# Where the splits of six weight matrices, a recurrence's exponents and a tanh's scaling are done in a decoder block on one core

## The chip, the cores and the metric

One core of a Trainium2 chip runs the whole block. The metric is the device time of one execution in microseconds, as the median of several runs. Engines are named as in the code: TensorE (`pe`), VectorE (`dve`), ScalarE (`act`), GpSimd (`pool`) and SyncE (`sp`, which here only issues DMAs).

## The reference

Four sequences (batches) of 512 tokens with 512 features, all in fp32. Each stage adds to its input and ends in a layer norm:

```
x = layernorm(x + recurrence(x))
    k, v, r = three mixed and projected inputs; per channel over the 512 tokens:
      m' = max(m + td, k);  num = exp(m+td-m')*num + exp(k-m')*v;  den likewise
      out = (exp(m-mo)*num + exp(k+tf-mo)*v) / (exp(m-mo)*den + exp(k+tf-mo)),  mo = max(m, k+tf)
    result = (sigmoid(r) * out) @ Wo
x = layernorm(x + (1-g)*x + g*A)
    sim = similarities of ctx (512 x 512) ; keep the 153 largest of each row
    A = (S + S^T)/2,  S = sigmoid(sim) * kept
x = layernorm(x + ffn(x))
    attention with 16 heads of 128 and rotary positions, then 4 experts (best 2 per token), both behind a layer norm
```

## The kernel before

**Opening.** `for j in range(PRODUCTS)` runs over 48 products: 4 batches x 3 projections (k, v, r) x 4 chunks of 128 channels. Every engine has its own queue, written out by hand, with the same index `j`: TensorE projects (`project`), ScalarE copies the product out (`product_out`) and prepares the mix of product j+8 (`mix_products`), GpSimd adds the mix (`mix`), SyncE stores it (`store_product`). Woven into this loop are batch 0's recurrence (`EXPS_AT`), the early splits of weights, the similarities, and, for j = 40 and 43, batch 0's output product and the transposes of its matrix A. One chunk of the recurrence (chunk `q`) is: SyncE loads k, v, r (`load_chain`), VectorE scans the running maximum and forms two exponents (`exponents`), ScalarE splits each into its negative and positive part with two `Relu`s and takes `Exp` of all four (2048 columns), GpSimd multiplies (`ev_products`), VectorE scans denominators and numerators (`sums`), GpSimd combines (`sum_products`), VectorE divides (`inverse`, `gated`). All of these share one tile, `wkv`, which the loads `load_tail` (x and sim of the batch) overwrite once `gated` of chunk 3 is done. Between these steps VectorE finds the 153rd largest of each row by rounds of eight (`search`: `max`, then `match_replace`; 80 rounds for batch 0).

**Batches.** For each batch `b` and each group `g` of 4 heads, TensorE projects q and k of two heads (`project_qk`), takes the scores of head 0 (`scores`), projects V for the group (`values`), transposes the probabilities and weighs V (`transpose_probs`, `weigh_values`), and ends with the output projection. ScalarE copies q and k with the halves of their rows swapped (`swapped`), GpSimd multiplies them by the sines (`sines`), VectorE by the cosines, and adds (`cosines`, `rotated`). VectorE takes the maxima, ScalarE the `Exp` (`exps`), VectorE normalises (`normalise`), ScalarE copies V and the transposed probabilities out (`pt_out`) and the weighed values (`ot_out`); GpSimd forms the remainders (`head_lo`). In batches 0 to 2 the group also carries chunk `g` of the next batch's recurrence, and of that batch's threshold search: rounds on VectorE for two row tiles, and for the other two a bisection in 32 steps, in which ScalarE counts (`count`: two `Sign` passes) and VectorE decides (`decide`). `counts(b, g)` lists the places.

**Tail.** Behind the groups of a batch come the layer norm, the gate, the experts (`expert_in`, `Gelu`, `hidden_lo`, `expert_out`), and for the next batch `half_tanh`, `adjacency` and `symmetric`, which make x2 out of similarities and thresholds.

**Weights.** Every fp32 weight matrix is used as two parts, `wh` (ScalarE's rounded copy, `weight_hi`) and `wl` (GpSimd's remainder, `weight_lo`), so a product is three matmuls (L1354 to L1356). Each of the 24 matrices (4 per group: V, q, k, output; 8 for the experts) is loaded and split once, in batch 0, and stored split for later batches (`store_split`). Six of them (`AHEAD`) are split already in the opening, in steps of five products, with their loads and stores in ScalarE's own DMA queue (`ahead`), and fetched back in batch 0; four more (group 0's) are split late in the opening (`SPLITS_AT`). In batch 0, matrix `n0+hh-1` is split behind head `hh` of a group with `n0 = 4*g + 4`, unless it is in `AHEAD`.

## Time and profile before

| | us |
|---|---|
| median of 3 runs | 1943.32 (1943.07 to 1946.87) |
| the profiled execution | 1946.54 |
| its span, first to last instruction | 1944.7 |
| TensorE busy (matmuls) | 1804.2 |
| VectorE busy | 1303.1 |
| ScalarE busy | 993.0 |
| GpSimd busy | 693.8 |
| mean granted clock of TensorE | 0.969 |

Times in the profile count from the span's start. The opening reaches to about 244 us, where the first head's projection begins; the groups of batch 0 reach to about 578. PE is TensorE, DVE is VectorE, ACT is ScalarE, POOL is GpSimd, SPq is SyncE's DMA queue. A granted clock of 1.00 is 2.4 GHz, 0.50 is 1.2 GHz.

### The profile page before, as it was taken

How to read it: one execution, taken by the hardware profiler on the slowest of the kernel's cores; microseconds unless marked ns; L12 is line 12 of the kernel's file. 1: busy time of each engine (PE TensorE's matmuls, PEld its weight loads, DVE VectorE, ACT ScalarE, POOL GpSimd, SP SyncE). 2: the span in 40 equal slices, each digit the busy share in tenths (PEclk: the TensorE clock that was granted, in tenths of full speed). 3: DMA queues.
4: the chain of work that ended last, by engine and by line, in shares of the span. 5: the costliest groups of instructions: out<-in, count | busy, mean ns of one | idle time of the engine just before them, and what ended most of it. 6: DMA issues, size and time to landing. Idle time of an engine off the chain costs nothing.

```text
span 1944.7 us, 22078 instructions
## 1 busy us (share of the span) xinstructions
PE 1804.2 (93%) x7392; PEld 1292.9 (66%) x7392; DVE 1303.1 (67%) x2643; ACT 993.0 (51%) x2030; POOL 693.8 (36%) x465
## 2 busy tenths in 40 slices
PE   8898978998989899999999999999999999999797
PEld 3343456776666776777767876677758877777576
DVE  7898867777677668778775587877865344434412
ACT  5565265666653446656643465665632354444221
POOL 4678233436463523333322223324312222222122
PEclk9998998998998999999998999999999999999899
DMA  8665553135373744233253633323333442332340
GB/s 306 258 238 205 227 189 129 66 142 188 110 297 123 267 173 152 103 146 133 101 217 141 222 109 146 130 103 146 149 154 135 168 151 87 130 130 87 130 173 22
DMA packets 37841, 305.64 MB, mean 157 GB/s; under 512 B 4560, under 2 KB 4944, under 8 KB 20064
## 3 DMA queue, kind: packets, MB, share of 16 engines
q1 hardware_dynamic: 35136, 285.31, 39.3%
q10 hardware_dynamic: 2592, 18.93, 2.6%
q8 instruction: 58, 0.95, 0.2%
q14 instruction: 55, 0.45, 0.1%
HBM read 229.77 MB, written 74.45 MB: 156 GB/s over the span
## 4 chain that ended last, share of the span: by engine, by line
PE 59%; DVE 15%; ACT 9%; POOL 6%; DVEq 5%; DMA 3%; issue 3%; ACTq 1%; POOLq 0%; SPq 0%
PE ps L1354 12%; PE ps L1356 12%; PE ps L1355 12%; PE ps L1399 7%; PE ps L1431 5%; POOL sh L537 3%; DVE qk L944 2%; PE ps L1335 2%; PE ps L1496 2%; PE ps L1346 2%; DMA ws<-in_wset 1%; DVE PrPT L968 1%; ACT signs L701 1%; DVE wkv L1053 1%; POOL w L547 1%
## 5 line engine op out<-in xcount | busy, mean ns | idle before, releaser
L1354 PE MATMUL ps<-xh,w 128*128 128x512 f32 x768 | 304.0, 396 | 6.5 <-ACT rc L855 2.7
L1356 PE MATMUL ps<-xh,w 128*128 128x512 f32 x768 | 299.5, 390 | 0.0
L1355 PE MATMUL ps<-xl,w 128*128 128x512 f32 x768 | 299.2, 390 | 0.0
L537 POOL TENSOR_TENSOR sh<-sh,rope 128x512 f32<-128x512 f32 x128 | 191.0, 1494 | 277.6 <-ACT sh L737 231.7
L1399 PE MATMUL ps<-qk 128*128 128x128 f32 (+3 forms) x512 | 177.9, 468 | 21.8 <-DVE qk L944 21.8
L701 ACT ACTIVATE signs<-tk,cand,sgn 128x512 bf16<-128x512 f32 x186 | 150.5, 814 | 87.6 <-DVE cand L999 73.6
L1431 PE MATMUL ps<-PrPT,Vg 128*128 128x512 f32 (+3 forms) x512 | 162.5, 462 | 29.4 <-ACT PrPT L750 26.7
L1354 PE MATMUL ps<-w,oh 128*128 128x512 f32 x448 | 185.4, 414 | 3.4 <-POOL ol L558 3.4
L553 POOL TENSOR_TENSOR ol<-of,oh 128x512 fp32r<-128x512 f32 x64 | 82.9, 1296 | 290.1 <-ACT oh L762 290.1
L746 ACT ACTIVATE PrPT<-ps,nmax 128x128 f32<-128x128 f32 (+3 forms) x256 | 132.6, 526 | 98.6 <-DVE nmax L960 97.7
L1355 PE MATMUL ps<-w,oh 128*128 128x512 f32 x448 | 179.1, 400 | 0.0
L1356 PE MATMUL ps<-w,ol 128*128 128x512 f32 x448 | 178.7, 399 | 0.0
L1354 PEld LDWEIGHTS ps<-xh,w 128*128 128x128 f32 x768 | 144.2, 188 | 51.6 <-issue 10.1
L558 POOL TENSOR_TENSOR ol<-of,oh 128x512 fp32r<-128x512 f32 x64 | 82.7, 1293 | 252.8 <-ACT oh L871 252.7
L735 ACT ACTIVATE sh<-ps,vec 64x512 f32<-64x512 f32 x128 | 87.8, 686 | 162.7 <-PE ps L1356 152.2
L960 DVE TENSOR_REDUCE nmax<-ps 128x1 f32<-128x128 f32 (+3 forms) x256 | 113.9, 485 | 77.7 <-PE ps L1401 73.5
L1356 PEld LDWEIGHTS ps<-xh,w 128*128 128x128 f32 x768 | 144.1, 188 | 31.0
L1355 PEld LDWEIGHTS ps<-xl,w 128*128 128x128 f32 x768 | 144.4, 188 | 28.4
L1431 PEld LDWEIGHTS ps<-PrPT,Vg 128*128 128x128 f32 x512 | 86.5, 200 | 94.6 <-issue 51.4
L109 DVE MAX8 m<-tk 128x8 f32<-128x512 f32 x200 | 137.5, 688 | 7.0 <-ACT simst L662 1.6
L944 DVE TENSOR_TENSOR qk<-rc,sh 128x512 f32<-128x512 f32 x128 | 106.1, 829 | 49.1 <-POOL sh L537 46.7
L111 DVE MATCH_REPLACE8 tk<-m,tk 128x512 f32<-128x512 f32 x200 | 135.3, 676 | 0.6 <-issue 0.6
(188 smaller groups left out, 3663.9 us busy)
## 6 DMA issues: line engine op xcount, KB each, us to landing
w<-w_scratch SPq DMA_DIRECT2D x78, 2048.0 KB, 8.0
w_scratch<-w SPq DMA_DIRECT2D x18, 2048.0 KB, 10.3
ws<-in_wset SPq DMA_DIRECT2D x36, 512.0 KB, 5.6
kvr_scratch<-h SPq DMA_DIRECT2D x48, 256.0 KB, 4.7
w_scratch<-w ACTq DMA_DIRECT2D x6, 2048.0 KB, 7.5
wkv<-kvr_scratch SPq DMA_DIRECT2D x16, 768.0 KB, 4.4
qk<-in_wset ACTq DMA_DIRECT2D x10, 512.0 KB, 11.0
sim_scratch<-simst SPq DMA_DIRECT2D x4, 1024.0 KB, 8.8
```

The source lines that it names most:

```text
L109: v.max(m8[:, t, :], tk[:, t, :])
L111: v.match_replace(tk[:, t, :], m8[:, t, :], tk[:, t, :], NEG)
L537: tt(sh[:, a, :], sh[:, a, :], rope[:, 1, :], ALU.mult).then_inc(s_rs, 1)
L701: ins = A(signs[:, t - 2, :], tk[:, t, :], ACT.Sign, bias=cand[:, t:t + 1].bitcast(F32), scale=sgn[:, t:t + 1], accum_out=cnt[:, t:t + 1])
L746: A(Pr[t], s_tile(t), ACT.Exp, bias=nmax[:, t:t + 1], accum_out=rsum[:, t:t + 1]).then_inc(s_P, 1)
L944: v.tensor_tensor(qk[:, hh % 2, a, :], rc[:, a, :], sh[:, a, :], ALU.add).then_inc(s_rope, 1)
L960: v.tensor_reduce(nmax[:, t:t + 1], s_tile(t), AX.X, ALU.max, negate=True).then_inc(s_nm, 1)
L1354: mm(dst, ah, bh, start=start, stop=False, skip_group_check=True)
L1355: mm(dst, ah, bl, start=False, stop=False, skip_group_check=True)
L1356: ins = mm(dst, al, bh, start=False, stop=stop, skip_group_check=True)
L1399: mm(dst, q[:, t * P:(t + 1) * P], k[:, 0:(t + 1) * P], start=True, stop=False, skip_group_check=True)
L1431: ins = mm(ps[:, PV, j * P:T], Vg[:, j, hh * P:(hh + 1) * P], PT[j], start=(i == 0), stop=(i == 3), skip_group_check=True)
```

## The change

It changes where several steps stand, and on which engine:

- The recurrence's exponents get their negative parts on VectorE (two `tensor_scalar`s with `min`, over 1024 columns each, behind a drain); ScalarE's two `Relu`s, its drain and the factor of `Exp` go, and `exponentials` is one `Exp`.
- Opening: the exponentials of chunks 0 to 2 come one product later; VectorE's rounds are 33 in front, then 3, 5 and 3 per chunk (3 and 5 in the last), where they were 30, then 3, 4 and 4.
- `AHEAD` holds V and q of groups 1, 2 and 3 (matrices 4, 5, 8, 9, 12, 13), where it was 4 to 9. So 6 and 7 are split within batch 0, and 12 and 13 are not. `LOADED` follows.
- Matrix 3 (output of group 0) is split behind head 0 of group 0, where it was split ahead of the group.
- `decide` for "start" stands ahead of the rotations of head 0, and for "keys" ahead of the recurrence's exponents; the places of the 32 steps in batch 0 are 9, 8, 8 and 7 per group, where they were 10, 9, 7 and 6.
- `(tanh + 1) * gamma` becomes four `Identity` passes with scale and bias on ScalarE (`scaled_tanh`), where VectorE had four `tensor_scalar`s: directly behind `half_tanh` in the opening, behind the copy of `combT` in the tails.

```diff
--- before.py
+++ after.py
@@ -50,7 +50,7 @@
 
 PRODUCTS = B * 3 * C
 
-EXPS_AT = (12, 19, 26, 33)
+EXPS_AT = (13, 20, 27, 33)
 SPLITS_AT = {29: (0,), 30: (1,), 32: (2,), 34: (3,), 44: (4,), 45: (5,)}
 MIXER_OUT_AT, ADJACENCY_AT = 40, 43
 
@@ -66,10 +66,10 @@
     if b + 1 == B:
         return ()
     if b == 0:
-        return (("start", "keys", "scored0", "weighed0", "weighed1", "weighed2", "scored3", "again", "weighed3", "out"),
-                ("start", "keys", "scored0", "weighed0", "weighed1", "weighed2", "scored3", "again", "out"),
-                ("start", "keys", "queries", "scored0", "scored3", "again", "out"),
-                ("start", "keys", "scored0", "scored3", "again", "out"))[g]
+        return (("start", "keys", "scored0", "weighed0", "weighed1", "weighed2", "scored3", "again", "out"),
+                ("start", "keys", "scored0", "weighed1", "weighed2", "scored3", "again", "out"),
+                ("start", "keys", "scored0", "weighed1", "weighed2", "scored3", "again", "out"),
+                ("start", "keys", "scored0", "weighed0", "scored3", "again", "out"))[g]
     return ("start", "weighed0", "weighed1", "weighed2", "weighed3", "out")
 
 
@@ -123,9 +123,9 @@
     return 4 * st + ((2, 0, 1, 3)[i] if st == 0 else i)
 
 
-AHEAD = tuple(range(4, 10))
+AHEAD = (4, 5, 8, 9, 12, 13)
 ORDER = AHEAD + tuple(n for n in range(MATS) if n not in AHEAD)
-LOADED = (2, 2, 1, 1)
+LOADED = (3, 3, 0, 0)
 FIRST = len(AHEAD) + 4
 
 
@@ -573,7 +573,6 @@
                 if j == 43:
                     root(("x1", 0))
             root(("x2", 0))
-            weight_lo(3)
             pool.wait_ge(s_const, 96)
             pool.sem_inc(s_Os, 2)
             for b in range(B):
@@ -591,7 +590,7 @@
                     both_sines(1)
                     if more:
                         ev_products(4 * b + 4 + g)
-                    if b == 0 and g > 0 and n0 - 1 not in AHEAD:
+                    if b == 0 and n0 - 1 not in AHEAD:
                         weight_lo(n0 - 1)
                     head_lo(4 * G, 0)
                     both_sines(2)
@@ -670,21 +669,19 @@
                 else:
                     A(stage[:, j % 4, :], ps[:, product_bank(j), :], ACT.Tanh, scale=0.5).then_inc(s_kev, 1)
 
-            def negative_part(q):
+            def exponentials(q):
                 act.wait_ge(s_dg, q + 1)
-                A(ee[:, 2:4, :], ee[:, 0:2, :], ACT.Relu, scale=-1.0)
-
-            def positive_part(q):
-                A(ee[:, 0:2, :], ee[:, 0:2, :], ACT.Relu)
-
-            def exponentials(q):
-                act.drain()
-                A(ee[:, :, :], ee[:, :, :], ACT.Exp, scale=-1.0).then_inc(s_e, 1)
+                A(ee[:, :, :], ee[:, :, :], ACT.Exp).then_inc(s_e, 1)
 
             def half_tanh(k):
                 act.wait_ge(s_sx, 16 * k + 16)
                 for t in range(TC):
-                    A(tx[:, t, :], sx[:, t, :], ACT.Tanh, scale=0.5).then_inc(s_xth, 1)
+                    A(tx[:, t, :], sx[:, t, :], ACT.Tanh, scale=0.5)
+
+            def scaled_tanh():
+                act.drain()
+                for t in range(TC):
+                    A(tx[:, t, :], tx[:, t, :], ACT.Identity, bias=gam[:, 0:1], scale=gam[:, 0:1]).then_inc(s_xth, 1)
 
             done = [0] * B
 
@@ -788,12 +785,10 @@
                     if j % 12 == 8:
                         sim_out(1 + j // 12, (2, 3))
                 if j in EXPS_AT:
-                    q = EXPS_AT.index(j)
-                    negative_part(q)
-                    positive_part(q)
-                    exponentials(q)
+                    exponentials(EXPS_AT.index(j))
                 if j == 39:
                     half_tanh(0)
+                    scaled_tanh()
                 if j % 5 == 1 and j // 5 < len(AHEAD):
                     weight_hi(AHEAD[j // 5])
                 if j % 5 == 4 and j // 5 < len(AHEAD):
@@ -802,7 +797,6 @@
                     weight_hi(u // 2, (u % 2,))
             act.wait_ge(s_const, 96)
             normed(0, 0, "ln1w", "ln1b")
-            weight_hi(3)
             for b in range(B):
                 more = b + 1 < B
                 for g in range(NG):
@@ -830,17 +824,13 @@
                             for t in range(TC):
                                 act.wait_ge(s_V, 4 * G + 4 + t + 1)
                                 nc.scalar.copy(Vg[:, t, :], ps[:, PJ + t, :]).then_inc(s_Ve, 1)
-                                if more and t == 0:
-                                    negative_part(4 * b + 4 + g)
-                                if more and t == 1:
-                                    positive_part(4 * b + 4 + g)
                                 if more and t == 2:
                                     exponentials(4 * b + 4 + g)
                         if 1 <= hh < 3:
                             swapped(G, g, hh + 1, 0)
                             swapped(G, g, hh + 1, 1)
                         pt_out(n)
-                        if b == 0 and (g > 0 or hh > 0) and n0 + hh - 1 not in AHEAD:
+                        if b == 0 and n0 + hh - 1 not in AHEAD:
                             weight_hi(n0 + hh - 1)
                         if f"weighed{hh}" in at:
                             count(b + 1)
@@ -861,6 +851,8 @@
                     half_tanh(b + 1)
                 act.wait_ge(s_cTp, b + 1)
                 nc.scalar.copy(combT[:, :], ps[0:E, SB, :]).then_inc(s_cTe, 1)
+                if more:
+                    scaled_tanh()
                 for e in range(E):
                     for i in range(C):
                         act.wait_ge(s_hs, 16 * b + 4 * e + i + 3)
@@ -1039,7 +1031,10 @@
                 v.scalar_tensor_tensor(ee[:, 0, :], kvr[:, 0, :], vec[:, COL["first"] + c:COL["first"] + c + 1],
                                        Mx[:, 0:T], ALU.add, ALU.subtract)
                 v.scalar_tensor_tensor(ee[:, 1, :], Mx[:, 0:T], td[:, c:c + 1], kvr[:, 0, :], ALU.add,
-                                       ALU.subtract).then_inc(s_dg, 1)
+                                       ALU.subtract)
+                v.drain()
+                v.tensor_scalar(ee[:, 2:4, :], ee[:, 0:2, :], 0.0, None, ALU.min)
+                v.tensor_scalar(ee[:, 0:2, :], ee[:, 0:2, :], -1.0, 0.0, ALU.mult, ALU.min).then_inc(s_dg, 1)
 
             def sums(q, between=0):
                 dve.wait_ge(s_e, q + 1)
@@ -1068,11 +1063,9 @@
                     v.tensor_tensor(x1[:, t, :], ps[:, bank + t, :], x1[:, t, :], ALU.add)
 
             def adjacency(k):
+                v.drain()
                 for t in range(TC):
                     dve.wait_ge(s_xth, 4 * k + t + 1)
-                    v.tensor_scalar(tx[:, t, :], tx[:, t, :], 1.0, gam[:, 0:1], ALU.add, ALU.mult)
-                v.drain()
-                for t in range(TC):
                     v.scalar_tensor_tensor(sx[:, t, :], sx[:, t, :], thr[:, t:t + 1], tx[:, t, :], ALU.is_ge,
                                            ALU.mult).then_inc(s_xA, 1)
                 v.drain()
@@ -1113,7 +1106,7 @@
             dve.sem_inc(s_ye, 4)
             dve.sem_inc(s_hs, 4)
             dve.wait_ge(s_sev, 6)
-            search(0, 30)
+            search(0, 33)
             dve.wait_ge(s_const, 96)
             v.tensor_copy(causal[:, :], xf[:, 0, 0:P])
             v.tensor_copy(identr[:, :], ident[:, :]).then_inc(s_pre, 1)
@@ -1124,10 +1117,11 @@
                 exponents(c)
                 search(0, 3)
                 sums(c)
-                search(0, 4)
+                search(0, 5)
                 inverse(c)
                 gated(c)
-                search(0, 4)
+                if c < C - 1:
+                    search(0, 3)
             search(0, ROUNDS * TC - searched[0])
             threshold(0)
             residual(0, PJ)
@@ -1148,16 +1142,16 @@
                     if g == 0 and b > 0:
                         moments(h)
                     search(k, START)
+                    if "start" in at:
+                        decide(k)
                     rotate(G, g, 0, 0)
                     rotate(G, g, 0, 1)
-                    if "start" in at:
+                    if "keys" in at:
                         decide(k)
                     if more:
                         exponents(4 * k + g)
                     rotate(G, g, 1, 0)
                     rotate(G, g, 1, 1)
-                    if "keys" in at:
-                        decide(k)
                     for hh in range(GH):
                         n = 4 * G + hh
                         maxima(n)
```

## Rows read from the trace of the kernel before

**Rows 1.** The page, busy us, share of the span and instructions of each engine.
```profile
PE 1804.2 (93%) x7392; PEld 1292.9 (66%) x7392; DVE 1303.1 (67%) x2643; ACT 993.0 (51%) x2030; POOL 693.8 (36%) x465
```

**Rows 2.** Timeline of TensorE, opening: start, us, what, [idle before <-releaser].
```profile
95.43 3.78 PE L1320 MATMUL ps<-PrPT 128*128 128x512 f32 x4 [9.60 <-ACT PrPT L653]
...
200.90 13.90 PE L1346 MATMUL ps<-qk,x 128*128 128x512 f32 x32
...
240.69 1.91 PE L1373 MATMUL ps<-ident,xn 128*128 128x128 f32 x16
```

**Rows 3.** Timeline of TensorE, groups 0 to 3 of batch 0, then batch 1.
```profile
263.35 0.80 PE L1399 MATMUL ps<-qk 128*128 128x128 f32 x2 [6.17 <-DVE qk L944]
...
282.02 2.40 PE L1431 MATMUL ps<-PrPT,Vg 128*128 128x512 f32 x8 [1.87 <-ACT PrPT L750]
...
363.91 2.40 PE L1431 MATMUL ps<-PrPT,Vg 128*128 128x512 f32 x8 [2.35 <-ACT PrPT L750]
...
441.46 4.04 PE L1431 MATMUL ps<-PrPT,Vg 128*128 128x512 f32 x8 [3.43 <-ACT PrPT L750]
...
469.48 1.11 PE L1416 MATMUL ps<-ident,PrPT 128*128 128x128 f32 x4 [3.07 <-DVE PrPT L968]
...
523.47 4.00 PE L1431 MATMUL ps<-PrPT,Vg 128*128 128x512 f32 x8 [2.35 <-ACT PrPT L750]
...
883.78 2.40 PE L1431 MATMUL ps<-PrPT,Vg 128*128 128x512 f32 x8 [0.16 <-ACT PrPT L750]
```

**Rows 4.** Two stretches: busy us (instructions) by engine, granted clock, DMA share, GB/s.
```profile
core 0: us, PE busy (x) PEld busy (x) DVE busy (x) ACT busy (x) POOL busy (x), PEclk, DMA share, GB/s
263.00:268.00 5.00, 4.65 (x13) 3.23 (x14) 3.91 (x9) 4.19 (x8) 1.08 (x1) 0.57 0.25 105
466.00:475.00 9.00, 5.93 (x18) 3.88 (x17) 8.16 (x12) 4.18 (x7) 6.30 (x5) 0.65 0.88 305
```

**Rows 5.** Timeline of ScalarE: end of the opening, start of batch 0, group 1.
```profile
215.53 2.19 ACT L687 ACTIVATE PrPT<-wkv 128x512 f32<-128x512 f32 x4 [15.27 <-DMA wkv<-sim_scratch]
...
242.37 1.45 ACT L769 ACTIVATE sh<-ps,vec 128x512 f32<-128x512 f32 x2 [0.88 <-PE ps L1373]
...
253.02 1.05 ACT L716 CAST w<-ws 128x1024 fp32r<-128x1024 f32 x1 [6.42 <-DMA ws<-in_wset]
...
357.83 1.07 ACT L675 ACTIVATE wkv<-wkv 128x1024 f32<-128x1024 f32 x1
...
360.89 1.91 ACT L682 ACTIVATE wkv<-wkv 128x2048 f32<-128x2048 f32 x1
```

**Rows 6.** Timeline of VectorE and GpSimd; last, VectorE's groups by shape in batch 3.
```profile
157.99 3.35 DVE L1053 RECIPROCAL wkv<-wkv 128x512 f32<-128x512 f32 x1 [3.38 <-POOL wkv L530]
...
181.17 1.23 DVE L1046 TENSOR_TENSOR_SCAN Dn<-wkv 128x512 f32<-128x512 f32 x1 [2.59 <-ACT wkv L682]
...
461.78 4.76 POOL L547 TENSOR_TENSOR w<-ws,w 128x1024 fp32r<-128x1024 f32 x2
...
463.37 3.32 DVE L968 TENSOR_SCALAR PrPT<-PrPT,rinv 128x128 f32<-128x128 f32 x2
...
L968 DVE TENSOR_SCALAR PrPT<-PrPT,rinv 128x512 f32<-128x512 f32 x16 | 7.7, 480 | 0.0
...
L968 DVE TENSOR_SCALAR PrPT<-PrPT,rinv 128x256 f32<-128x256 f32 x16 | 5.6, 348 | 0.0
```

**Rows 7.** Timeline of TensorE and GpSimd, tail of batch 1.
```profile
1033.73 5.68 PE L1556 MATMUL ps<-PrPT,rc 4*128 4x512 f32 x8 [0.66 <-ACT rc L863]
...
1039.93 0.63 PE L1355 MATMUL ps<-w,oh 128*128 128x512 f32 x1
1040.36 0.63 PE L1356 MATMUL ps<-w,ol 128*128 128x512 f32 x1
...
1039.21 2.72 POOL L558 TENSOR_TENSOR ol<-of,oh 128x512 fp32r<-128x512 f32 x2 [0.21 <-ACT oh L871]
```

**Rows 8.** Timeline of SyncE's DMA queue, then DMA issues of the opening (KB, us to landing).
```profile
195.13 0.94 SPq L359 DMA_DIRECT2D w_scratch<-w  x2
...
wkv<-kvr_scratch SPq DMA_DIRECT2D x5, 768.0 KB, 5.6
```

## The prediction

> **What bounds the kernel now.** I read the page first: TensorE is busy for 1804 of 1944.7 us [rows 1], so what can be won is mostly its idle time and the time that it runs at the lower of its two clock levels. Then TensorE in order of time: in the opening it stops early (9.6 us at 95.43 is the longest stop), but runs through from 200.9 to 242 [rows 2]. In batch 0 it stops once or twice in each group of heads, and the same place in batch 1 costs only 0.16 us [rows 3]. Then the clock by stretches: two of those stops are each followed by some us at a granted clock near 0.6 [rows 4]. Last ScalarE, VectorE, GpSimd and SyncE around those stops [rows 5 to 8]. The reader is to see that early stops of the opening are not its end: what ends it is a DMA that a VectorE chain lets go late, and that the groups of batch 0 are longer than those of later batches for four reasons, which the change touches one by one.
>
> **Matrix 3 no longer split ahead of the first head.** ScalarE sits in `weight_hi(3)` until its DMA lands at 253.0 (6.42 us idle), and the swapped copies of head 0 are queued behind it; TensorE waits 6.17 us at 263.35 for the rotated head [rows 3, 5]. After the change this split comes behind `pt_out(0)`, where ScalarE waits for TensorE anyway. The decisions moved ahead add some 0.5 us of VectorE work in front of the rotation, but it waits for the swapped copy there. I count the whole 6.2 us, and 2.0 us of clock: 4.65 us of busy time at a clock of 0.57 is 2.0 us more than at full clock [rows 4]. Bounds: 4 (a part of the clock stays low) to 8.2. The split behind the first head is what group 2 has today (matrix 11); GpSimd then has its lower half and head 0's remainder in front of the sines of head 2. I take nothing for it in groups 0 and 1, as group 2 shows no wait for it; uncovered, it would cost up to 4.8 us per group, the two halves of a split [rows 6].
>
> **Rectifiers off ScalarE.** In each group `Relu` is run twice over 1024 columns, 1.07 us each, between the copies of V, ahead of `Exp` (1.91 us), the last copy of V and `pt_out` [rows 5]. TensorE waits for exactly that: 1.87, 2.35, 3.43 and 2.35 us in groups 0 to 3 of batch 0 [rows 3]. Some 2.15 us leave the queue, and in group 2 a further pass ("queries", two `Sign`s, some 1.6 us) leaves it as well. The wait should fall to what batch 1 has, 0.16: gain 1.7 + 2.2 + 3.3 + 2.2 = 9.4 us. In groups 2 and 3 the eight matmuls behind the wait take 4.0 us, not 2.4 [rows 3], 1.6 us each at the lower level: 3.2 us more. Batches 1 and 2 have 0.16 us left there: no gain. Bounds: 0 (another queue entry comes last) to 12.6.
>
> **The same work on VectorE.** Two `tensor_scalar`s over 1024 columns in each of 16 chunks. No row has this width. 256 columns take 348 ns and 512 take 480 [rows 6]; continued, 1024 take 0.74 us, two and a drain about 1.5 us. From below nothing excludes that price; from above, twice the 480 ns each, 1.9 us for two plus waits for GpSimd. In the groups they stand between the rotations of head 0 and head 1. Behind them are queued the rotations of head 1, the maxima of head 0 and the second scan. The decision that leaves the place between (0.5 us) pays a third, and since `Exp` still waits for the third copy of V in batches 1 and 2, its end does not move; VectorE's own wait for it there takes up the rest. I take 0 in the groups, and up to 0.5 us for each of 12 as the bound.
>
> **Other matrices ahead.** 12 and 13 are split early now, 6 and 7 late; each group of batch 0 then has two splits (the last five), not 0, 1, 4 and 5. Their DMAs are the same bytes: SyncE fetches two of the early ones back for each of groups 1, 2 and 3, not four and two, and loads the others raw in between. Today GpSimd's lower half of matrix 12 (4.76 us, from 461.78) lies on the `normalise` of head 2 in group 2: two `tensor_scalar`s take 3.32 us there [rows 6], and TensorE waits 3.07 us at 469.48 [rows 3] and then runs some 5.5 us at a mean of 0.65 [rows 4], about 2.8 us lost. This goes: 5.9 us. The like in group 3 (matrix 16) stays. Splits 6, 10 and 14 stand behind head 3, like matrix 10 in group 1 today. The passes that now stand there ("weighed1", "weighed2", in group 3 "weighed0") are about as long as the casts that leave; I count nothing for them, at most 1 us for the one that comes on top in group 3. Bounds of this part: 3.1 to 6.
>
> **The opening.** Its end is set so: `gated(3)` lets `load_tail` go; the stores of two split matrices are issued at 195.13, after GpSimd's last early split [rows 8]; stores and loads together land at 215.5, 20.4 us later; ScalarE, idle until then for 15.3 us [rows 5], runs `half_tanh`; then products 40 to 47 and the two transposes follow back to back up to 240.7 [rows 2]. Two things move.
> First the landing. The chain of VectorE gets 4 x 1.5 = 6.0 us longer. Its rounds per chunk stay 11; the three rounds more at the start fill a gap in which it waited for the first load. But before each later load's use there are only 3 rounds (3 x 1.6 = 4.8 us) where 4 stood, and the load takes 5.6 [rows 8]: three waits of 0.9, 2.7 us. Gone are the waits of 3.38 us (157.99, GpSimd between split and sums, cured by the exponentials one product later) and 2.59 us (181.17, ScalarE's rectifiers) [rows 6]. Together +2.7 us, and GpSimd's last early split, stores and landing go with it. TensorE's early gains (the wait of 9.6 us shortens, as ScalarE meets the wait for the exponents one product later) end before product 40 and are lost there.
> Second the tanh. `scaled_tanh` adds four passes with two pointers each, 1.45 us for two of such [rows 5], so 2.8 us ahead of `product_out(40)`, for which product 42 waits (0.2 us of slack now): +2.6. VectorE's own four `tensor_scalar`s vanish, but it needed the tiles only after the same copies. Opening: +5.3 us. Bounds: +0.6 (all waits of the chain gone: 2.1 us earlier, tanh +2.7) to +12 (ScalarE is stuck in the cast of an early matrix, whose load lands late, and `Exp`, now behind it, comes some 6 us late).
>
> **Tails.** `scaled_tanh` also stands ahead of the first `Gelu` in batches 0 to 2: 2.8 us. TensorE covers part with the `be2` matmuls (up to 1039.4) and the first two products, six matmuls 0.43 us apart, so it wants the third remainder at 1042; GpSimd has it by 1040.6 today and would by 1043.3 [rows 7]: some +1.2 us each. In batch 0 a later wait for the split of 20 and 21 gives it back, as VectorE is 2 us earlier there. Tails: +2.4; bounds 0 to 6.
>
> **Sum.** -8.2 - 9.4 - 3.2 - 5.9 + 5.3 + 2.4 = -19.0 us. The profiled execution took 1946.5 us with a span of 1944.7; so 1927.5 for a profiled one. It lay 3.2 us above the median 1943.3 of the three runs, against which I forecast 1924.3, say 1924.
>
> **Rivals.** (a) As summed, 1924; own range 1918 to 1930; chance 0.48.
> (b) The opening gives up more, +11 instead of +5.3, since `exponentials(2)` waits behind the cast of the sixth early matrix; for it speaks that this matrix's load is issued only two products earlier, over ScalarE's queue; against it that VectorE has three rounds (4.8 us) to do before it needs the result: 1930; 0.17.
> (c) The opening costs only +0.6 and the dips of clock that I left (behind `with_bias` in group 0, behind matrix 16 in group 3) go too, some 3.5 us: 1924 - 4.7 - 3.5 = 1916; 0.15.
> (d) The rectifiers' removal does not reach TensorE, since another entry (the pass "scored0", or maxima that come later) ends last: 12.6 us stay: 1937; against it stands batch 1, where that pass is missing and the wait is 0.16; 0.08.
> (e) The new VectorE operations are held up by GpSimd. The row at 463.37 shows what that is: two operations that take some 0.55 us together elsewhere took 3.32 while GpSimd's halves of 2.4 us each ran [rows 6]. If each of the new ones waits for one 1.3 us product (sines or mix), that is 2.5 us a chunk: +10 in the opening, and in 12 groups 0.9 us beyond the slack of 1.6, +11: 1945; 0.06. The Trainium skill, SBUF — State Buffer, "SBUF: two separate sides", speaks against this part of the change: an op in VectorE's two-port form and a GpSimd op exclude each other for the whole instruction, and the later one stands still. By that rule each meeting costs the rest of GpSimd's instruction, which would be the 1945 of this case if every one met; the trace agrees in that one row.
> (f) The other side: in the opening `Exp` falls behind the early matrices' casts in all of chunks 1, 2 and 3, whose loads come over ScalarE's own queue. Each costs 9 us of chain, some 26 in all: 1950, slower. It decides from 19 us of delay on, and from 23 it is measurably slower. Against it: two of the casts stand well before the next exponentials, and VectorE has three rounds in between; 0.06.
>
> **How the numbers follow.** 0.2% (3.9 us) is about what a measurement of this kernel can tell from no change. (a), (b), (c) and (d) are faster by more: 0.88; (e) the same: 0.06; (f) slower: 0.06. The range from 1911 to 1940 takes in (a) to (d) with their own spread and leaves out (e) and (f).
>
> **What the changed kernel's profile would show.** Right: no wait over 1 us at the first scores of batch 0; waits for `PT` behind V below 0.6 us in its four groups; no wait for `normalise` at head 2 of group 2, one left in group 3; the mixer output at about 201, the tails' first products 1 us later; the landing of the similarities at 217 to 219. Wrong: VectorE's new operations much above 0.74 us; a long stall of ScalarE for an early matrix's load near product 26; the opening's transposes after 250; a wait for matrix 6 or 7 at the start of group 1.

## Result and profile after

The changed kernel takes 1952.9 us (median of 5 runs, 1951.5 to 1954.1) against 1943.3: ratio 1.0045, 95% interval 1.0031 to 1.006. It is slower. The profiled execution took 1951.5 us with a span of 1949.7, 5.0 more than before. The medians are 9.6 us apart (8.7 by the ratio), so some 4 us of the loss stand in no stretch of the table below; measured again beside the later runs, the kernel before had medians of 1944.4 to 1945.9. TensorE itself is busy for less, 1794.1 us against 1804.2 [rows 1]:

```profile
PE 1794.1 (92%) x7392; PEld 1284.0 (66%) x7392; DVE 1340.4 (69%) x2659; ACT 972.0 (50%) x2014; POOL 686.6 (35%) x465
```

To see where the time went, cut the span where TensorE starts the transposes ahead of each batch's groups and ahead of its tail (us; the differences come from unrounded starts):

| stretch | before | after | difference | forecast |
|---|---|---|---|---|
| opening | 240.7 | 256.7 | +16.0 | +5.3 |
| groups of batch 0 | 346.6 | 334.5 | -12.1 | -26.7 |
| tail 0 | 107.5 | 106.8 | -0.7 | 0 |
| groups of batches 1 and 2, together | 634.6 | 631.2 | -3.4 | 0 |
| tails 1 and 2, together | 198.8 | 202.5 | +3.7 | +2.4 |
| groups of batch 3 | 299.2 | 299.2 | 0 | 0 |
| last tail | 117.4 | 118.8 | +1.4 | 0 |
| sum | 1944.7 | 1949.7 | +5.0 | -19.0 |

**Opening.** TensorE's timeline, the lines that answer to [rows 2]. The early stop has moved and grown from 9.6 to 18.0 us; the mixer output is 13.3 us later, the transposes 16.0.

```profile
162.31 2.93 PE L1314 MATMUL ps<-PrPT 128*128 128x512 f32 x3 [18.03 <-ACT PrPT L652]
...
214.16 2.31 PE L1340 MATMUL ps<-qk,x 128*128 128x512 f32 x5
...
256.74 1.91 PE L1367 MATMUL ps<-ident,xn 128*128 128x128 f32 x16
```

The timeline of VectorE shows the chain: first three lines of the kernel before, then the changed kernel. Read it with the starts of the running maximum's scan (L1028; L1036 before): 71.7, 103.4, 136.3 and 171.2 before, 76.7, 113.9, 150.6 and 184.9 after.

```profile
66.61 0.23 DVE L1118 CAST causal<-sh 128x128 fp32r<-128x128 f32 x1
66.76 0.22 DVE L1119 CAST identr<-ident 128x128 fp32r<-128x128 f32 x1
66.89 0.17 DVE L1120 CAST wgh<-wg 128x16 fp32r<-128x16 f32 x1
```

```profile
71.72 2.44 DVE L1111 CAST causal<-sh 128x128 fp32r<-128x128 f32 x1 [0.43 <-issue]
74.08 1.30 DVE L1112 CAST identr<-ident 128x128 fp32r<-128x128 f32 x1
75.31 1.25 DVE L1113 CAST wgh<-wg 128x16 fp32r<-128x16 f32 x1
76.63 0.18 DVE L1115 TENSOR_TENSOR wgl<-wg,wgh 128x16 fp32r<-128x16 f32 x1
76.72 1.22 DVE L1028 TENSOR_TENSOR_SCAN Mx<-td,wkv 128x512 f32<-128x512 f32 x1
...
113.94 1.23 DVE L1028 TENSOR_TENSOR_SCAN Mx<-td,wkv 128x512 f32<-128x512 f32 x1 [5.95 <-DMA wkv<-kvr_scratch]
...
116.74 0.69 DVE L1036 TENSOR_SCALAR wkv<-wkv 128x1024 f32<-128x1024 f32 x1
117.35 0.69 DVE L1037 TENSOR_SCALAR wkv<-wkv 128x1024 f32<-128x1024 f32 x1
...
150.55 1.37 DVE L1028 TENSOR_TENSOR_SCAN Mx<-td,wkv 128x512 f32<-128x512 f32 x1 [5.00 <-DMA wkv<-kvr_scratch]
```

Three things stand there. The small casts, which took 0.23, 0.22 and 0.17 us at 66.6 before, take 2.44, 1.30 and 1.25 us: the three more rounds moved them beside GpSimd's half of a matrix and the products behind it (GpSimd's lines follow). The chunk loads are late twice, by 5.95 and 5.00 us. And the new operations are cheap in the opening, 0.69 us each and 0.61 apart.

```profile
71.71 2.37 POOL L547 TENSOR_TENSOR w<-qk,w 128x1024 fp32r<-128x1024 f32 x1 [1.69 <-ACT w L713]
74.02 2.50 POOL L517 TENSOR_TENSOR mkr<-tmp 128x512 f32<-128x512 f32 x2
```

The queues of ScalarE and SyncE, and then the DMA issues of 60 to 216 us (KB, median us to landing; 5.6 in [rows 8]), show why: ScalarE's store of a split matrix (2 MB) and its two loads now leave 0.6 us ahead of the load of chunk 1, and the next such store, at 137.27, 3.4 us ahead of the load of chunk 2. In the kernel before (first two lines), the load of chunk 2 left 1.2 us ahead of the store, and VectorE did not wait.

```profile
130.04 0.32 SPq L368 DMA_DIRECT2D wkv<-kvr_scratch  x1
131.24 0.33 ACTq L723 DMA_DIRECT2D w_scratch<-w  x1
```

```profile
102.85 0.33 ACTq L720 DMA_DIRECT2D w_scratch<-w  x1
103.22 0.45 ACTq L724 DMA_DIRECT2D qk<-in_wset  x1
...
103.43 0.32 SPq L368 DMA_DIRECT2D wkv<-kvr_scratch  x1
...
wkv<-kvr_scratch SPq DMA_DIRECT2D x4, 768.0 KB, 10.2
```

**Sum of the opening.** From the starts above: first chunk +5.0 (4.8 of rounds, 4.2 of casts and 0.4 of issue, less the wait of 4.4 that they fill); from the end of a chunk to the next scan +4.3, +3.7 and -1.6; inside the chunks +1.3, 0, +1.0 and +2.3. That is +16.0 when `gated(3)` ends (197.7 before, 213.7 after). The similarities land 14.9 us after that, against 17.8 before, so `half_tanh` starts only 13.0 us later (228.57 against 215.53 [rows 5]); `scaled_tanh` then takes 2.93 us, and the transposes are 16.0 us late again:

```profile
228.57 2.19 ACT L679 ACTIVATE PrPT<-wkv 128x512 f32<-128x512 f32 x4 [15.06 <-DMA wkv<-sim_scratch]
230.83 2.93 ACT L684 ACTIVATE PrPT<-PrPT,gam 128x512 f32<-128x512 f32 x4
```

**Batch 0.** TensorE's timeline, answering to [rows 3]. No wait at the first scores; at the weighing of head 0 1.62, 1.24, 1.26 and 1.24 us (before 1.87, 2.35, 3.43, 2.35). Each is followed by a new one at head 1's probabilities (1.44, 0.79, 0.81 and 1.46) and a longer one at head 2's scores (1.29 to 1.30 against 0.60; heads count from 0). The 3.07 us of group 2 are gone, those of group 3 stay.

```profile
289.24 2.40 PE L1425 MATMUL ps<-PrPT,Vg 128*128 128x512 f32 x8 [1.62 <-ACT PrPT L747]
301.16 0.66 PE L1410 MATMUL ps<-ident,PrPT 128*128 128x128 f32 x4 [1.44 <-DVE PrPT L960]
306.27 0.49 PE L1393 MATMUL ps<-qk 128*128 128x128 f32 x2 [1.29 <-DVE qk L936]
...
335.53 4.00 PE L1425 MATMUL ps<-PrPT,Vg 128*128 128x512 f32 x8 [2.25 <-ACT PrPT L747]
...
371.25 2.40 PE L1425 MATMUL ps<-PrPT,Vg 128*128 128x512 f32 x8 [1.24 <-ACT PrPT L747]
...
449.72 2.40 PE L1425 MATMUL ps<-PrPT,Vg 128*128 128x512 f32 x8 [1.26 <-ACT PrPT L747]
...
528.18 2.40 PE L1425 MATMUL ps<-PrPT,Vg 128*128 128x512 f32 x8 [1.24 <-ACT PrPT L747]
...
556.64 0.66 PE L1410 MATMUL ps<-ident,PrPT 128*128 128x128 f32 x4 [3.05 <-DVE PrPT L960]
```

Windows of the changed kernel (columns as in [rows 4]): the lower clock stands behind the waits at head 3 of groups 0, 1 and 2. In group 0 it stood there before as well (0.50 in 325 to 330 of the kernel before); in groups 1 and 2 it is new, and it is gone behind head 0's wait in groups 2 and 3, where the eight matmuls take 2.40 us instead of 4.0. Over batch 0's groups TensorE is busy for 298.4 us instead of 304.8 and idle for 36.1 instead of 41.8.

```profile
335.00:340.00 5.00, 4.47 (x11) 2.73 (x12) 1.62 (x6) 3.46 (x7) 2.35 (x1) 0.62 0.25 103
413.00:418.00 5.00, 4.06 (x9) 2.40 (x10) 1.97 (x7) 3.51 (x8) 2.35 (x1) 0.66 0.37 138
492.00:497.00 5.00, 4.59 (x11) 2.82 (x12) 1.50 (x6) 3.39 (x7) 2.35 (x1) 0.66 0.27 106
```

Group 1 on VectorE, the changed kernel: two new operations (the first 1.61 us beside GpSimd's sines; it takes 1.6 to 1.7 us in 9 of the 12 groups that carry one, and 0.69 in the other 3), the rotation of head 1, then the maxima at 362.50.

```profile
357.51 1.61 DVE L1036 TENSOR_SCALAR wkv<-wkv 128x1024 f32<-128x1024 f32 x1
359.05 0.68 DVE L1037 TENSOR_SCALAR wkv<-wkv 128x1024 f32<-128x1024 f32 x1
...
362.50 1.68 DVE L952 TENSOR_REDUCE nmax<-ps 128x1 f32<-128x128 f32 x4
```

From these maxima to the weighing it is 8.75 us; before it was 10.83 (353.08 to 363.91). So ScalarE's queue did get 2.1 us shorter, but TensorE's wait fell by 1.1: the maxima themselves come 1.0 us later.

**Tail of batch 1**, TensorE and then GpSimd [rows 7]: TensorE stops for the first remainder, which GpSimd began at 1036.45 before and begins at 1041.54 now.

```profile
1039.32 1.06 PE L1550 MATMUL ps<-PrPT,rc 4*128 4x512 f32 x1
1043.22 0.77 PE L1348 MATMUL ps<-w,oh 128*128 128x512 f32 x1 [2.84 <-POOL ol L558]
...
1041.54 6.60 POOL L558 TENSOR_TENSOR ol<-of,oh 128x512 fp32r<-128x512 f32 x4 [30.84 <-ACT oh L863]
```

### The profile page after: what moved, and what is told of

It is laid out like the page before. It is cut to its first block, busy times and chain, and to the rows that moved or that the text cites. A ratio compares the mean times of both kernels' runs of the same rounds, so it can differ in the third digit from the quotient of the medians.

```text
span 1949.7 us, 22082 instructions
## 1 busy us (share of the span) xinstructions
PE 1794.1 (92%) x7392; PEld 1284.0 (66%) x7392; DVE 1340.4 (69%) x2659; ACT 972.0 (50%) x2014; POOL 686.6 (35%) x465
## 4 chain that ended last, share of the span: by engine, by line
PE 56%; DVE 18%; DVEq 7%; ACT 7%; POOL 4%; issue 3%; DMA 3%; ACTq 0%; SPq 0%; POOLq 0%
PE ps L1348 12%; PE ps L1350 12%; PE ps L1349 12%; PE ps L1393 7%; PE ps L1425 5%; DVEq L112 3%; POOL sh L537 2%; DVE qk L936 2%; DVE m L109 2%; PE ps L1340 2%; PE ps L1490 2%; DVE wkv L1048 2%; DVE PrPT L960 1%; POOL w L547 1%; DVEq L110 1%
## 5 line engine op out<-in xcount | busy, mean ns | idle before, releaser
L537 POOL TENSOR_TENSOR sh<-sh,rope 128x512 f32<-128x512 f32 x128 | 187.0, 1463 | 276.5 <-ACT sh L734 226.1
L1348 PE MATMUL ps<-w,oh 128*128 128x512 f32 x448 | 185.7, 414 | 11.6 <-POOL ol L558 11.4
L698 ACT ACTIVATE signs<-tk,cand,sgn 128x512 bf16<-128x512 f32 x186 | 150.6, 815 | 71.8 <-DVE cand L991 62.0
L952 DVE TENSOR_REDUCE nmax<-ps 128x1 f32<-128x128 f32 (+3 forms) x256 | 113.5, 484 | 71.7 <-PE ps L1395 67.7
## 6 DMA issues: line engine op xcount, KB each, us to landing
w_scratch<-w SPq DMA_DIRECT2D x18, 2048.0 KB, 10.5
```

What stands on the lines that cost most here:

```text
L537: tt(sh[:, a, :], sh[:, a, :], rope[:, 1, :], ALU.mult).then_inc(s_rs, 1)
L698: ins = A(signs[:, t - 2, :], tk[:, t, :], ACT.Sign, bias=cand[:, t:t + 1].bitcast(F32), scale=sgn[:, t:t + 1], accum_out=cnt[:, t:t + 1])
L952: v.tensor_reduce(nmax[:, t:t + 1], s_tile(t), AX.X, ALU.max, negate=True).then_inc(s_nm, 1)
L1348: mm(dst, ah, bh, start=start, stop=False, skip_group_check=True)
```

## Experiments

All are edits of the changed kernel unless said otherwise, and each has its ratio to the kernel before, measured beside it. The changed kernel's is 1.0045; 0.001 is 1.9 us. "T" is the start of the transposes that end the opening (256.7 in the changed kernel). T and the stretches come from one execution each. The same code gave T 256.1 to 258.1 in the five kernels, the changed one included, that have its opening, and a tail of batch 1 or 2 took 96.8 to 99.4 us in the two kernels that have them as before. Of that last spread TensorE's waits explain nothing (2.2 to 2.6 us in all of them); the granted clock does (0.66 in 1032 to 1047 of the kernel before, 0.89 in the same 15 us of the kernel before with matrix 3 moved). Tail 0 of the changed code took 106.3 to 108.6. So differences under some 2.5 us in T or in a tail are not given to an edit here. Batch 0's groups took 333.8 to 335.9 us in the changed kernel and the eight that differ from it in the opening or the tanh alone.

**The opening's timing put back, in four steps.**

```
- search(0, 33) ... 3, 5, 3 per chunk      + search(0, 30) ... 3, 4, 4 per chunk
- EXPS_AT = (13, 20, 27, 33)               + EXPS_AT = (12, 19, 26, 33)
```

Both edits: 

> The changed kernel with only the opening's timing put back: 30 rounds ahead, 3, 4 and 4 in each chunk, and the exponentials behind products 12, 19, 26 and 33. Theory (loads): the opening's 16 us are the first chunk 5.0 us later plus two waits of 6.0 and 5.0 us for chunk loads that landed 10.5 us after their issue, because only 3 rounds stood in front of them and ScalarE's store and loads of a matrix left at the same time. With the old timing the first chunk starts near 72 again and the waits for loads are under 2 us, but the rectifiers on VectorE stay, 1.4 us a chunk: the mixer output near 205, the whole kernel 1943 to 1945. Rival (rectifiers): the longer chunks themselves push the chain out of step and the opening stays within 3 us of the changed kernel's: 1950 or more.


Measured: 0.9999 (0.9991 to 1.0008), T 249.3, mixer output 205.1. One part of the theory failed: the load of chunk 2 left at 132.04, 0.5 us behind ScalarE's store, took 10.3 us, and VectorE waited 4.17 us for it.

The second alone: 

> The changed kernel with only the places of the exponentials put back (12, 19, 26, 33), its rounds kept. Theory (loads): the place of the exponentials decides little; the two waits for chunk loads stay at 5 to 6 us unless the load's issue moves against ScalarE's transfers, so the kernel stays within 3 us of 1952.9. Rival (order on ScalarE): the exponentials one product later, behind the casts of the early matrices and their waits, are what costs; then this alone gives back 8 us or more: 1945 or less.


Measured: 1.002 (1.0012 to 1.0029), T 253.1. The wait for chunk 1's load is 0.56 us, that for chunk 2's 5.49.

The first alone: 

> The changed kernel with its rounds put back (30, then 3, 4 and 4 in each chunk), the exponentials staying behind products 13, 20, 27 and 33. With the places alone put back the transposes came at 253.1, with both at 249.3, against 256.7. Theory (the first chunk starts 5 us late because three more rounds push its exponents and casts into GpSimd's half matrix and product; the places decide only where ScalarE's transfers fall): the transposes between 250 and 253, 1946 to 1949. Rival (the late exponentials alone hold the chain up as soon as VectorE is early): 1951 or more.


Measured: 0.9999 (0.999 to 1.0008), T 251.0.

Both, with the opening's rectifiers on ScalarE as well: 

> The changed kernel with the opening of the kernel before, rectifiers on ScalarE there too; only the scaled tanh stays new in the opening, and the groups stay as changed. Theory: the mixer output is back near 201 and the two transposes come 2.6 us later than before, so some 13 us of the 16 come back: 1952.9 - 13.4 = 1939.5. Rival (the groups live on the late opening): batch 0's gain of some 12.7 us exists because VectorE and the transfers are 16 us behind and shrinks when the opening ends earlier; then 1943 or more.


Measured: 0.9994 (0.9984 to 1.0004), T 245.1.

The opening is where the loss is: put back whole but for the tanh, it returns 11.6 us of T and 9.9 us by the ratio. Batch 0's groups then take 334.3 us, and 334.0, 333.8 and 334.0 in the other three, so their gain does not live on a late opening: the rival's cause falls. Its number does not (median 1945.3, range 1938.8 to 1947.5, where the rival said 1943 or more and the theory 1939.5; the profiled execution took 1939.5), and what the profile does not show of these 5.8 us stays open. The parts do not add up: rounds alone 5.7, places alone 3.6, both 7.4.

**Rectifiers back in the opening alone**, rounds and places as changed. 

> The changed kernel with the rectifiers of the opening's four chunks back on ScalarE, its rounds and places of the exponentials kept. With the old timing this step brought the transposes from 249.3 to 245.1. Theory (parts add up): here too 4 to 5 us, the transposes near 252 and 1948 to 1949. Rival (with the new timing ScalarE's longer exponentials, 2.1 us each, are as long as VectorE's part, so nothing moves, or the wait for the loads takes it): 1951 or more.


Measured: 1.0065 (1.0053 to 1.0078), T 260.5. T is 3.8 us later, where the same step under the old timing brought it 4.2 us forward. The time is in the rival's range (1951 or more), but its reason, that nothing moves, does not fit; by the ratios the two intervals still touch. ScalarE's cast of the last late half is at 198.1 here and VectorE waits 4.20 us for `Exp` in chunk 3. Which placement is better seems to depend on the timing around it.

**The small casts ahead of the last three rounds.**

```
- search(0, 33); casts; exponents(0)        + search(0, 30); casts; search(0, 3); exponents(0)
```

> The changed kernel with VectorE's three small casts and the subtraction ahead of the first chunk put before the last three of the 33 rounds, all else kept. In the kernel before they took 0.8 us at 66.6, in the changed one 5.0 us at 71.7, beside GpSimd's half of a matrix at 71.71 and its products behind it. Theory (a meeting with GpSimd that the three rounds shifted the casts into): they take under 1.5 us again, the first chunk starts near 72.5 instead of 76.7, and the mixer output comes up to 4 us earlier: 1949. If the later loads then land beside ScalarE's transfers all the same, it is less. Rival (the casts are slow after 33 rounds wherever they stand, or the chain regains nothing): within 1 us of 1952.9.


Measured: 1.0038 (1.0025 to 1.005), within the changed kernel's interval; T 255.0. VectorE's timeline: the casts take 0.23, 0.22 and 0.17 us again and the scan starts at 72.3, as forecast, but now the scan and the exponents stand beside the same work of GpSimd (1.22, 0.75 and 0.74 us in the changed kernel), and 3 of the 4.4 us are gone again by 78.0. The meeting is moved, not removed.

```profile
72.34 2.33 DVE L1028 TENSOR_TENSOR_SCAN Mx<-td,wkv 128x512 f32<-128x512 f32 x1
74.74 1.53 DVE L1031 SCALAR_TENSOR_TENSOR wkv<-wkv,vec,Mx 128x512 f32<-128x512 f32 x1
76.20 1.75 DVE L1033 SCALAR_TENSOR_TENSOR wkv<-Mx,td,wkv 128x512 f32<-128x512 f32 x1
```

**ScalarE's transfers one product later**, for the fourth and fifth early matrix.

```
-   if j % 5 == 4: ahead(j // 5)
+   if j in (20, 25): ahead(j // 5 - 1)      # ahead of exponentials
+   if j in (4, 9, 14, 29): ahead(j // 5)
```

> The changed kernel with ScalarE's store and two loads of the fourth and fifth early matrices issued at the next product (20 and 25, ahead of the exponentials there) instead of behind products 19 and 24. In the changed kernel those transfers leave at 102.85 and 137.27, and the chunk loads issued at 103.43 and 140.65 land some 10 us later; in the kernel before such a load left 1.2 us ahead of the store and landed in 5.6. Theory (transfers in one another's way): the second chunk's load lands in under 7 us, VectorE's wait for it falls from 6.0 us to under 2.5, and the mixer output comes 3 to 8 us earlier: 1945 to 1950. Rival (the load takes 10 us for another reason, or ScalarE now stalls for the later matrix and the chain loses it there): 1952 or more.


Measured: 1.002 (1.0011 to 1.0029), T 254.2, mixer output 209.9. The queues and VectorE, same kernel: a load issued 1.5 us ahead of the store is waited for 0.64 us (landing 5.2 us after its issue); the next one, 2.3 us behind a store, 5.34 us (10.3).

```profile
102.10 0.32 SPq L368 DMA_DIRECT2D wkv<-kvr_scratch  x1
103.59 0.33 ACTq L720 DMA_DIRECT2D w_scratch<-w  x1
107.29 1.23 DVE L1030 TENSOR_TENSOR_SCAN Mx<-td,wkv 128x512 f32<-128x512 f32 x1 [0.64 <-DMA wkv<-kvr_scratch]
...
131.77 0.33 ACTq L720 DMA_DIRECT2D w_scratch<-w  x1
134.04 0.32 SPq L368 DMA_DIRECT2D wkv<-kvr_scratch  x1
144.29 3.38 DVE L1030 TENSOR_TENSOR_SCAN Mx<-td,wkv 128x512 f32<-128x512 f32 x1 [5.34 <-DMA wkv<-kvr_scratch]
```

One kernel thus holds both cases, with three rounds ahead of each. The theory holds, and the other kernels bear it out (last section). Its price is less clean: the second chunk starts 6.7 us earlier than in the changed kernel (107.3 against 113.9), 2.5 of which were there at the first chunk (74.3 against 76.7, one cast slowed instead of three); 4.3 are left at the mixer output and 2.5 at T.

**The tanh's scaling back on VectorE.** 

> The changed kernel with the tanh's scaling back on VectorE, all else kept. Theory: the wait of 2.8 us at the opening's product 42 goes, and in the three tails ScalarE's first Gelu comes 2.8 us earlier of which TensorE has 1 to 2 us each: 1952.9 - 2.6 - 2 to 4 = 1946.5 to 1948.5. Rival: in the tails the four scalings lie on VectorE's own path again (adjacency, then the expert sums), and only the opening's 2.6 come back: 1950.


Measured: 0.9992 (0.9983 to 1.0001), better than either theory: by the ratios the scaling on ScalarE costs 10.3 us. From the mixer output to T it is 39.5 us instead of 42.5 (39.8 before); tails 1 and 2 take 97.9 and 97.8 instead of 101.2, but tail 0 109.6 instead of 106.8, with a wait of 5.66 us for `Gelu` (1.55 in the changed kernel).

**Matrix 3 split ahead of the first head again**, and the same edit on the kernel before. 

> The changed kernel with matrix 3 split ahead of the first head again. Theory, the forecast's term: the wait of 6.2 us for the first rotated head is back with 2.0 us of clock, of which the wait of 1.62 us at the weighing and of 1.44 us at the next head's probabilities give back up to 3: 1952.9 + 5 to 8. Rival (in the changed kernel the opening ends 16 us later, so the matrix has long landed and the split costs only its own 1 to 2 us): 1952 to 1955.


Measured: 1.0077 (1.0062 to 1.0093). The wait of 6.15 us is back, batch 0's groups take 341.5 us: the split is worth 6.9, by the ratios 6.2.

> The kernel before with one edit: matrix 3 is split behind the first head, as in the changed kernel. Theory: worth 6.9 us in the changed kernel (341.5 against 334.6 us for batch 0's groups), and the same here: 1943.3 - 6 to 7.5, that is 1936 to 1937.5. Rival (the kernel before has other waits of its ScalarE queue behind it that take part of it back, since its rectifiers and its decisions stand in the way): 1938 to 1942.


Measured: 0.9968 (0.9957 to 0.9979), batch 0's groups 338.7 instead of 346.6: 7.9. The whole kernel gains 6.2 us by the ratio; its median, 1938.8, lies in the rival's range, though the groups show no part of the gain taken back.

**Rectifiers and decisions of the groups put back.**

```
  rotate(G, g, 0, 0); rotate(G, g, 0, 1)
+ if "start" in at: decide(k)          # from ahead of the rotation
  if more: exponents(4 * k + g)
  rotate(G, g, 1, 0); rotate(G, g, 1, 1)
+ if "keys" in at: decide(k)           # from ahead of exponents
```

The rectifiers alone: 

> The changed kernel with the rectifiers of the groups back on ScalarE, between the copies of V; those of the opening stay on VectorE. By the waits at the weighing of head 0 (1.87, 2.35, 3.43 and 2.35 us before, 1.24 to 1.62 after) their removal gave batch 0 only 4.7 us and the clock behind them: theory: batch 0's groups 334.6 + 5 to 7 us, batches 1 and 2 longer by 1 to 2 each (they are 1.1 and 2.1 shorter in the changed kernel): slower by 7 to 11, 1960 to 1964. Rival (the VectorE part costs what the ScalarE part gains, through head 1's rotations and later maxima): within 2 us of 1952.9.


Measured: 1.0051 (1.0037 to 1.0065). Batch 0's groups 335.0, batches 1 and 2 1.1 and 1.8 us longer, tails 0 to 2 2.2 us shorter in all; the waits at the weighing 2.32, 1.32, 1.32 and 1.28.

The decisions alone: 

> The changed kernel with VectorE's first two decisions of each group back behind the rotations (the first behind head 0's, the second behind head 1's), the passes of ScalarE as changed. The rectifiers proved worth under 1 us, yet the waits at the weighing of head 0 fell from 1.87, 2.35, 3.43 and 2.35 us to 1.62, 1.24, 1.26 and 1.24. Theory (the decisions' place did that: ScalarE's second pass of the count no longer waits for a decision behind the rotations): batch 0's groups get 5 us or more longer, batches 1 and 2 by 1 to 2: 1958 to 1962. Rival (it is the pass that left the queue in group 2, and otherwise nothing): within 2 us of 1952.9; or even faster, if the decisions in front of the rotation cost the 1.3 us waits for the rotated head 3.


Measured: 1.0037 (1.0023 to 1.005). Batch 0's groups 334.4, those of batches 1 and 2 within 0.6 us of the changed kernel's; waits 1.24, 1.37 and 1.38 in groups 0 to 2. The theory fails.

Both: 

> The changed kernel with both the rectifiers of the groups back on ScalarE and the two decisions back behind the rotations. Each alone left the waits at the weighing of head 0 at 1.3 to 1.4 us and the kernel within 1 us. Theory (either edit shortens the queue to a floor that another entry sets, so the second is free): with both back the waits are 1.9 to 3.4 us again as in the kernel before, batch 0's groups 4 to 6 us longer: 1957 to 1959. Rival (the waits fell by what else moved, the early matrices or the passes of the count): within 2 us of 1952.9, waits at 1.3.


Measured: 1.0063 (1.0051 to 1.0076). Batch 0's groups 338.5; waits 2.21, 2.33, 2.33 and 2.38. In batch 0 two edits share one gain of 3.9 us, and the first one made takes nearly all of it. In batches 1 and 2 the 3.4 us are the rectifiers': they alone, put back, cost 2.9, the decisions alone 0.2.

**Early matrices 4 to 9 again.** 

> The changed kernel with matrices 4 to 9 split early as in the kernel before, all else kept (the passes of the count as in the changed kernel). Theory, the forecast's own term: the wait of 3.07 us for the normalisation at head 2 of group 2 comes back with its clock, 5.9 us, and groups 2 and 3 have four late splits each beside the passes that now stand there: 1952.9 + 6 to 9. Rival (the opening's DMAs, casts and stores are unchanged in number, and the splits in the groups are hidden wherever they stand): within 2 us.


Measured: 1.0057 (1.0043 to 1.007), less than expected and not clear of noise, as the interval overlaps with the changed kernel's. The wait for the normalisation is back (3.27 us at 477.7, head 2 of group 2), but batch 0's groups grow by 1.2 us only: the dip of clock that followed the wait at 492 in the changed kernel is missing (10 us there 0.83, here 1.00). The opening is 1.7 us longer and tail 0 1.6, both no clearer than the spread named above.

**Combinations.** The groups as changed, the opening as before, the tanh scaled on ScalarE in tail 0 alone. 

> The groups as in the changed kernel, the opening as in the kernel before (30 rounds, then 3, 4 and 4, exponentials behind 12, 19, 26 and 33, rectifiers on ScalarE, adjacency scaled on VectorE), the tanh scaled on ScalarE in the tail of batch 0 alone. Theory (the stretches between the transposes add up, each keeps its own length): 240.7 to 242.5 for the opening, then 334.4, 106.6, 316.1, 97.9, 316.1, 97.8, 299.3 and 118.5: 1927.4 to 1929.2 of span, 1929 to 1931. Rival (a stretch grows when the one ahead ends earlier): 1936 or more.


Measured: 0.9936 (0.9924 to 0.9949), median 1931.7. T 240.9; batch 0's groups 337.3, 3 us more than expected, tails 106.4, 97.7 and 96.7. The early matrices stay 4, 5, 8, 9, 12 and 13 here. The stretches add up but for these 3 us, and the trace shows most of them: TensorE waits 2.40 us at 548.08 for head 3's rotation in group 3, which VectorE does in 2.84 us (545.18) beside GpSimd's two halves of a matrix (from 545.12); in the changed kernel the same operation began 0.2 us ahead of these halves and took 0.69 us, and there is no such wait.

```profile
548.08 0.49 PE L1414 MATMUL ps<-qk 128*128 128x128 f32 x2 [2.40 <-DVE qk L951]
```

And the pass of the count moved behind the weighing:

```
- ("start", "keys", "scored0", "weighed1", "weighed2", "scored3", "again", "out")     # groups 1, 2
+ ("start", "keys", "weighed0", "weighed1", "weighed2", "scored3", "again", "out")
```

> The kernel combined_1 with the pass of the count that stands between head 0's exponentials and the copies of V in batch 0's groups moved behind the weighing (of head 0, 1 or 3, where none stood). Theory: this pass, 1.6 us of ScalarE, is the floor of 1.2 to 1.3 us left at the weighing of head 0, since batches 1 and 2, without it, wait 0.16: the four waits go below 0.4, and batch 0's groups get 3 to 5 us shorter: 1927 to 1929 against 1931.7. Rival (maxima that come later behind VectorE's exponents are the floor, or the pass costs its time where it stands now): within 1.5 us of 1931.7.


Measured: 0.9923 (0.9911 to 0.9936), median 1930.1, the lowest here, though its interval overlaps with the last one's. All four waits at the weighing of head 0 are gone, and batch 0's groups take 333.7 instead of 337.3. At head 1's probabilities TensorE now waits 1.57 us in every group (0.84 to 1.49 in the kernel above), so 3.6 of 5.0 us arrive. The pass was the floor.

## Why the prediction was wrong

Forecast 1924 and faster; it came slower, at 1952.9, and one of the forecast's own signs of being wrong came with it, transposes after 250 (256.7). Of the 24.0 us between -19.0 and +5.0, the opening holds 10.7 and batch 0's groups 14.6; the small parts nearly cancel.

- **The opening, +5.3: failed; measured +16.0.** "The three rounds more at the start fill a gap": they do (4.4 us of it), but the first chunk is 5.0 us later, as the casts behind them came beside GpSimd. "The load takes 5.6": that was a median of loads that had left ahead of ScalarE's transfers or over 10 us away from them; with the new timing two of three left behind them and took 10.5 and 9.9. VectorE's share was right in sign and too dear (0.69 us, not 0.74, per operation). I priced each queue's move but not which of two queues comes first.
- **The tanh in the opening, +2.6: right** as read from the mixer output to the transposes, 42.6 against 39.8 us, with 3.0 back when undone. The tanh as a whole was mis-sized: forecast at +5.0 with the tails, it gives back 10.3 us by the ratios when undone.
- **Matrix 3, -8.2: right in mechanism**, 6.9 here and 7.9 alone on the kernel before.
- **Rectifiers, -12.6 with the clock: failed.** TensorE did not wait "for exactly that". The queue got 2.1 us shorter, but the same work now stands ahead of the maxima on VectorE (1.0 us later in group 1), a term that I set to 0; behind it the pass "scored0" is a floor of 1.3 us, and what is left is shared with the decisions. Together they gave 3.9 us in batch 0. That was rival (d), to which I gave 0.08; its counter-argument, batch 1's wait of 0.16, was the very sign that the pass mattered. The clock's 3.2 us at the eight matmuls of groups 2 and 3 did come (2.40 us each), but new dips stand at head 3 of groups 1 and 2.
- **Other matrices, -5.9: half wrong.** The wait went as forecast, but time and clock were given back within the same group; the groups gained 1.2. The 2.8 us of clock in this term are those of 5.5 us at 0.50; at the mean of 0.65 that the forecast names beside them they would be 1.9.
- **Tails, +2.4: measured +3.7** for batches 1 and 2; undone alone, the edit gives back 3.4 and 3.5, 2.84 of each as TensorE's wait, and the tails of the kernel before happened to be long by their clock. TensorE stops for the first remainder, not the third, so the cover that I counted up to 1042 was not there. In tail 0 the edit seems to gain 2.8, where I had 0: TensorE waits 1.55 us for `Gelu` there and 5.66 without it, but tails 0 of the same code differ by up to 2.3.
- **Groups of batches 1 and 2, 0: measured -3.4.** I expected no gain there from 0.16 us of waiting. With rectifiers and decisions back these stretches are 317.3 each, as before, and nearly all of it is the rectifiers'.
- **Last tail, 0: measured +1.4.** All kernels made from the changed one have it (118.2 to 118.9), the kernel before with matrix 3 moved has not (117.5). Its code is the same, and TensorE waits no longer in it (10.3 us against 10.4); the granted clock is lower (0.82 in 1861 to 1871, against 0.95 in 1857 to 1867 before). Why it is lower stays open.
- **Rivals.** (f) named the right stretch and the right side, with another cause: ScalarE was not late for `Exp`; it waited for VectorE (10.48 us at 118.07). (e) was half there: in the groups the first new operation took 0.9 to 1.0 us longer beside GpSimd in 9 of 12, but in the opening the meetings hit not the new operations but what the rounds pushed in front of them.

## What to carry to other kernels

Before moving work by a few microseconds, list for both timings which transfers of other queues leave just ahead of the critical load and which VectorE work falls beside GpSimd's long operations: here undoing the shift in timing that brought these two about returned 7.4 us of T. Price work put in front of the bound engine in every place where it stands: the tanh's scaling cost about as much. A wait at the end of a queue belongs to all its entries and to its start: compare it with a place where single entries are missing, and count on the first of several edits only. Cut the span at fixed landmarks of the bound engine; the groups' pieces were stable to about 1 us, the opening and the tails to some 2.5, and so the best version could be put together from the pieces: 1.2% faster than the changed kernel, 0.8% than the one before.

## What was not expected of the hardware

- VectorE's casts of 128 or 16 columns took 1.25 to 2.44 us each beside GpSimd's subtraction and products, and 0.17 to 0.23 elsewhere; each ended within 0.1 us of the end of a GpSimd operation. `max` and `match_replace` of 512 columns beside such a subtraction kept their 0.69 and 0.68 us. The Trainium skill, SBUF — State Buffer, "SBUF: two separate sides", states that of a VectorE operation in a two-port form and a GpSimd operation the one that starts first has the shared port pair for its whole instruction, while the other is blocked. The trace agrees, where a cast of 0.23 us lost 2.2.
- A load of 768 KB took 5.2 us when it left 1.5 us ahead of a 2 MB store and two 512 KB loads on another queue, 10.5 us when it left 0.6 us behind the store, and 10.3 when 2.3 us behind. All 18 traces agree: the opening's chunk loads took 5.1 to 6.0 us when issued 1.1 to 1.5 us ahead of such a store (7 loads), 9.4 to 10.9 us when 0.3 to 3.4 us behind it (22), and 4.0 to 5.1 us when 10 us or more away from one (25).
- Two `tensor_scalar` operations over 1024 columns in fp32 take 0.69 us each, where 512 columns take 0.48 [rows 6].
